# Second layer's value matmuls in two runs per block, and another order of the second expert's projection, in a two-layer transformer kernel

## The chip, the cores and the metric

The kernel runs on one core of one Trainium2 chip. The metric is device time in microseconds (us) from launch to end. A core has five engines with instruction queues of their own: TensorE (PE, its weight loads PEld), VectorE (DVE), ScalarE (ACT), GpSimd (POOL) and SyncE (SP), which here issues nearly all transfers. They meet at semaphores only.

## The reference, cut to what matters

```python
x = L0_attn_x                                  # (4, 512, 128) float32
xn = _layernorm(x)
x = x + _L0_attn_ref(xn, ...) + _L0_ffn_ref(xn, ...)   # causal softmax attention, 16 heads of 8;
                                               # router: best 2 of 8 experts, silu(gate) * up, down
xn = _layernorm(x)
x = x + _L1_attn_ref(xn, ...) + _L1_ffn_ref(xn, ...)   # attention over the 64 best keys; fp4 linear layers

# _L1_attn_ref, per batch and head
key_scores = x @ Wks + bks
masked = where(causal, key_scores, -inf)
top_k_idx = minimum(top_k(masked, 64), pos)
logits = q . k[top_k_idx] / sqrt(8)
out = softmax(logits) . v[top_k_idx]
return out @ Wo.T + bo
```

## The kernel before

Everything for one batch (512 tokens in four blocks of 128) stays in on-chip memory. The program makes five turns, called T0 to T4 here. T0 works on layer 0 of batch 0, T1 to T3 on layer 0 of batch i beside layer 1 of batch j = i - 1 (and the first steps of batch i + 1), T4 on layer 1 of batch 3. The order of the steps in a turn is written out by hand: `schedule()` returns one list of named steps (`last_schedule()` that of the last turn), and each engine's program walks through the same list and issues what its own part of a named step is. So the list sets the order inside each engine, and semaphores set the order between them. A step in which an engine has no part leaves no trace in its program.

The first half of a turn with both layers is the expert phase. For each of 8 experts: `expert_in0` (TensorE L763, gate and up projection, in two halves of two token blocks; ScalarE's silu L1611 belongs to it), `expert_mul0` (VectorE L1332, product), `expert_turn0` (TensorE L690 into `o_ps`, four transposes; ScalarE's copy to `hT`), `expert_out0` (TensorE L782, down projection). The steps of the second layer's chain are put between them by `CHAIN`, whose numbers are half experts: `xT1` (transposes of xn, L690 into `scores`, copied by ScalarE to `xext`), `in1` (key scores L860 and queries L861), `values_in1`, `turn_scores1` (transposes of the key scores), four steps `ahead1` on VectorE (which key stands ahead of which, L1350 to L1359), `ranks1` (TensorE L883), and on to the masks. Ahead of it all: `statistics1` and `normalize1` (VectorE L1258). GpSimd's part of `statistics1` is `deviation` (L1812) and then the addition of the output bias to `x1b` (L1821), which waits for x1 and for the store of the batch before.

The second half has the attention of the second layer. Score tiles are computed twice: queries by keys for the row maxima (`score1`, `max1`), and keys by queries for the exponentials (`exp1` 0 to 10, TensorE L981 to L990, ScalarE L1663). The negated maxima come into the second product as extra rows of `qs`: VectorE splits them, TensorE transposes them (`turn_maxima1`), ScalarE copies them to `negT`, and SyncE stacks them with three transfers (L626); this is done in two parts, the second for blocks 2 and 3. The exponentials of block 2 are `exp1` 5 to 7, those of block 3 `exp1` 8 to 10. `values1` multiplies a block's probabilities by its values (TensorE L1010, own keys, weights of 16 columns at four column positions) and, in blocks 1 to 3, by the gathered ones (L1016, weights of 64 columns at two positions), into all 512 columns of `o_ps`, one bank. A float32 matmul appears as two instructions in the trace. After it come `copy_out1` (ScalarE), `turn_out1` (TensorE) and `divide1` (VectorE). `score0`/`max0`, the maxima tiles of the first layer (TensorE L809 and L811, VectorE L1342), are filled in between these steps by the constants `MAX0_...`; in this part they use the banks `u_ps` and `y_ps` in turn, so that each waits for the reduction of the tile two before it.

Of the kernel before, what the change touches and what calls it, by code (L numbers as in the profile page):

```python
# [22 lines left out]
EXPERTS = 8  # L23
# [24 lines left out]
def shape_constants():  # L48
# [21 lines left out]
    for k, a in f.items():  # L70
# [26 lines left out]

CHAIN = (("xT1", 0), ("in1", 1), ("values_in1", 1), ("turn_scores1", 1), (("ahead1", 0), 2),  # L100
# [8 lines left out]
MAX0_LEAD = 2  # L109
MAX0_NEGATE = 1  # L110
MAX0_TURN = (1, 0, 1, 2)
MAX0_SECOND = 3
MAX0_BY_EXP = (1, 3, 3, 2, 1, 0, 0, 0, 1, 0, 0)
MAX0_OUT = (1, 4)
MAX0_BY_FFN = (2, 2, 0, 0)
# [14 lines left out]


BESIDE = sum(MAX0_BY_HALF)
EARLY = BESIDE + MAX0_LEAD + MAX0_NEGATE + sum(MAX0_TURN) + MAX0_SECOND + sum(MAX0_BY_EXP)


def schedule(max0_by_half, first=False):
# [8 lines left out]
    def add(*names):  # L145
        order.extend((name, None) if isinstance(name, str) else name for name in names)

    def maxima0(count):
        for _, k in zip(range(count), tiles0):
            add(("score0", k), ("max0", k))  # L150
# [5 lines left out]


    add("statistics1", ("expert_mul0", (0, 0)), ("expert_mul0", (0, 1)), "normalize1")
    for e in range(EXPERTS):
        for half in range(2):  # L160
            if e < EXPERTS - 1:
                add(("expert_in0", (e + 1, half)), ("expert_mul0", (e + 1, half)))
            add((("expert_turn0", "expert_out0")[half], e))
            add(*[name for name, at in CHAIN if at == 2 * e + half])
            maxima0(max0_by_half[2 * e + half])
            maxima1(MAX1_BY_HALF[2 * e + half])
    add("moe0")
# [9 lines left out]
    for n, (t, g) in enumerate(EXP_TILES1):  # L177
        maxima1(MAX1_BY_EXP[n])
        if n == 4:
            add(("negate1", 1))  # L180
        add(("exp1", n))
        maxima0(MAX0_BY_EXP[n])
        if n == QUANTIZE_AT:
            add("quantize1")
        if n in VALUES_AT:
            add(("values1", VALUES_AT.index(n)))
        if t and g == 8:
            add(("copy_out1", t - 1))
        if t and g is None:
            add(("turn_out1", t - 1), ("divide1", t - 1))  # L190
        if n == 4:

            add(("turn_maxima1", 1), ("values1", 1))
            maxima0(MAX0_SECOND)
    maxima0(EARLY - sum(name == "score0" for name, _ in order))
    add(("values1", NB - 1), ("copy_out1", NB - 1))
# [82 lines left out]
def build(nc, ins, out, debug=None):  # L279
    CAT, _ = shape_constants()  # L280
    with ExitStack() as ctx:
# [10 lines left out]
        def at(signal, b, k):  # L292

            return b * per_batch[signal.name] + k
# [9 lines left out]
        def max_bank(n, first):  # L304
# [3 lines left out]
            if n < BESIDE:  # L308
                return score_banks[2 + n % 2]
            if n < EARLY:  # L310
                return (u_ps, y_ps[:, :])[(n - BESIDE) % 2]
# [373 lines left out]
        def _(pe):  # L685
# [310 lines left out]
            def values1(b, t):  # L996

                tiles = [n for n, (u, _) in enumerate(EXP_TILES1) if u == t]
                pe.wait_ge(exp_done[1], at(exp_done[1], b, tiles[-1] + 1))
                if t == 0:  # L1000
                    pe.wait_ge(times_done, at(times_done, b, 2))
                    pe.wait_ge(neg_copied[1], at(neg_copied[1], b, 1))
                else:
                    pe.wait_ge(o_copied[1], at(o_copied[1], b, t))
                    if t == 1:
                        pe.wait_ge(neg_copied[1], at(neg_copied[1], b, 2))
                for g in range(4):
                    for k in range(4):
                        h = 4 * g + k
                        last = nc.tensor.matmul(o_ps[32 * k:32 * k + VW, blk(g)], vaug[1][:, t, h, :],  # L1010
                                                probs[tiles[h // 8] % RING][:, P * (h % 8):P * (h % 8) + P],
                                                start=True, stop=True, tile_position=(0, 32 * k))
                    for k in ((0, 2) if t else ()):

                        h = 4 * g + k
                        last = nc.tensor.matmul(o_ps[32 * k:32 * k + 2 * GW, blk(g)],  # L1016
                                                vgath[:, t - 1, h:h + 2, :].rearrange("p h v -> p (h v)"),
                                                probs[tiles[2] % RING][:, P * (h // 2):P * (h // 2) + P],
                                                start=False, stop=True, tile_position=(0, 32 * k), skip_group_check=True)
                last.then_inc(pv_done[1], 1)  # L1020
# [754 lines left out]
        def _(pool):  # L1775
# [34 lines left out]
            def deviation(b, l):  # L1810
                pool.wait_ge(var_ready[l], at(var_ready[l], b, 1))
                nc.gpsimd.tensor_tensor(rstd[l][:, :], var[l][:, :], cf("minus_half"), ALU.pow).then_inc(rstd_ready[l], 1)  # L1812

            def turn(i, j, following):
                for name, b, k in active(i, j, following):
                    if name == "statistics1":
                        deviation(b, 1)
                        pool.wait_ge(x1_ready, at(x1_ready, b, 1))
                        if b:
                            pool.wait_ge(stored, at(stored, b - 1, 16))  # L1820
# [49 lines left out]
```

## Time and profile before

| | |
|---|---|
| median of three runs | 659.07 us (657.35 to 660.85) |
| the profiled execution | 658.38 us |
| its span, first to last instruction | 656.7 us |
| TensorE matmuls busy | 543.1 us, 83% |
| VectorE busy | 452.9 us, 69% |
| ScalarE busy | 272.0 us, 41% |
| GpSimd busy | 118.6 us, 18% |
| mean granted TensorE clock | 0.927 of full |

A row of the timeline gives start, duration, engine, line, operation, tiles written and read, shapes and count; idle time of the engine ahead of it and what ended that stand in square brackets. Rows of several instructions run from the first start to the last end. In the profiled execution the turns with both layers begin at about 110, 258 and 403 us, the last one at about 546.

### The profile page before, as it was taken

What the parts mean: (1) busy time and instruction counts of PE and PEld (TensorE: products, weight loads), DVE (VectorE), ACT (ScalarE), POOL (GpSimd) and SP (SyncE); (2) the same over time, 40 slices, a digit from 0 to 9 for tenths busy, and PEclk for the clock granted to TensorE, in tenths of its full rate; (3) what the DMA queues carried; (4) which work ended last, traced back from release to release, by engine and by line L of the source; (5) the groups of instructions that cost most, each with busy time, mean ns of one, the idle gap of its engine ahead of it and who ended that gap; (6) DMA issues with size and microseconds to landing.
All of it is one profiled execution on the core that took longest, in us unless ns stands there. A gap on an engine that the chain in (4) does not pass through costs nothing.

```text
span 656.7 us, 11602 instructions
## 1 busy us (share of the span) xinstructions
PE 543.1 (83%) x4469; PEld 352.1 (54%) x4469; DVE 452.9 (69%) x1148; ACT 272.0 (41%) x508; POOL 118.6 (18%) x214
## 2 busy tenths in 40 slices
PE   4895887897899798897898897997898795768686
PEld 3685335675556346675556345775556253445443
DVE  3798694689776685689866795589855555677541
ACT  4421583440343586440333694440343691311332
POOL 2600261000200163000200263000200362000200
PEclk9998597999899899999999899899999797866797
DMA  6510103033000104032000103032000000040000
GB/s 193 137 42 19 49 1 96 1 106 83 3 3 2 51 1 114 1 106 83 3 4 1 52 1 113 1 106 67 3 4 1 4 1 17 24 148 2 1 4 16
DMA packets 19830, 27.31 MB, mean 42 GB/s; under 512 B 3008, under 2 KB 18880, under 8 KB 19008
## 3 DMA queue, kind: packets, MB, share of 16 engines
q1 hardware_dynamic: 17664, 25.54, 13.2%
q10 hardware_dynamic: 2112, 1.05, 0.6%
q8 instruction: 35, 0.57, 0.4%
q14 instruction: 19, 0.16, 0.1%
HBM read 18.25 MB, written 7.93 MB: 40 GB/s over the span
## 4 chain that ended last, share of the span: by engine, by line
PE 50%; DVE 28%; ACT 8%; issue 8%; DMA 3%; POOL 1%; SPq 1%; DVEq 0%; ACTq 0%; POOLq 0%
PE o_ps L848 5%; DVE negm L1419 5%; PE gu_ps L763 4%; DVE negm L1342 4%; PE scores L831 4%; PE o_ps L1010 3%; PE scores L981 3%; PE o_ps L1016 2%; PE y_ps L782 2%; PE gu_ps L690 2%; PE scores L809 2%; PE scores L964 2%; PE scores L969 2%; ACT probs L1663 2%; ACT probs L1626 2%
## 5 line engine op out<-in xcount | busy, mean ns | idle before, releaser
L1807 POOL TENSOR_SCALAR_AFFINE_SELECT probs<-probs 128x128 f32<-128x128 f32 (+2 forms) x176 | 70.0, 405 | 138.1 <-ACT probs L1626 133.3
L1626 ACT ACTIVATE probs<-scores 128x512 f32<-128x512 f32 (+1 forms) x176 | 84.5, 574 | 18.0 <-PE scores L831 17.9
L1663 ACT ACTIVATE probs<-scores 128x1024 f32<-128x1024 f32 x44 | 44.5, 1024 | 80.5 <-PE scores L985 71.9
L1342 DVE TENSOR_REDUCE negm<-scores 128x1 f32<-128x512 f32 (+3 forms) x113 | 69.8, 665 | 11.3 <-PE scores L811 10.7
L1419 DVE TENSOR_REDUCE negm<-scores 128x4 f32<-128x768 f32 (+1 forms) x56 | 54.2, 992 | 16.1 <-PE scores L969 15.1
L763 PE MATMUL gu_ps<-wgu,xnT 128*128 128x256 f32 x224 | 60.1, 391 | 1.2 <-issue 1.2
L1833 POOL TENSOR_TENSOR probs<-probs,const 128x1024 f32<-128x1024 f32 x8 | 18.9, 2383 | 223.4 <-ACT probs L1663 223.4
L831 PE MATMUL scores<-qs,ks 99*128 99x512 bf16 (+3 forms) x256 | 51.0, 329 | 8.6 <-DVE kparts L1267 4.7
L848 PE MATMUL o_ps<-probs,vaug 128*16 128x128 f32 (+3 forms) x512 | 49.7, 486 | 1.7 <-ACT oraw L1582 1.2
L1611 ACT ACTIVATE sg<-gu_ps 128x256 f32<-128x256 f32 x56 | 21.5, 384 | 66.6 <-PE gu_ps L763 64.2
L964 PE MATMUL scores<-mask_qk,constb 128*128 128x384 bf16 (+1 forms) x112 | 42.3, 378 | 3.9 <-DVE negm L1419 3.7
L1332 DVE SCALAR_TENSOR_TENSOR hb<-sg,wtok,gu_ps 128x128 f32<-128x128 f32 x112 | 33.7, 342 | 16.7 <-ACT sg L1611 11.7
L831 PEld LDWEIGHTS scores<-qs,ks 99*128 99x128 bf16 x256 | 23.8, 105 | 39.3 <-ACT probs L1626 21.2
L1285 DVE RECIPROCAL sums<-gu_ps 128x16 f32<-128x16 f32 x32 | 8.2, 256 | 51.4 <-PE gu_ps L690 51.1
L809 PE MATMUL scores<-ks,qs 96*128 96x128 bf16 (+3 forms) x187 | 41.3, 291 | 2.5 <-DVE negm L1342 2.2
L763 PEld LDWEIGHTS gu_ps<-wgu,xnT 128*128 128x128 f32 x224 | 38.7, 192 | 7.4 <-issue 1.6
L969 PE MATMUL scores<-ks,qs 96*128 96x192 bf16 (+1 forms) x256 | 42.3, 261 | 0.0
L782 PE MATMUL y_ps<-wdown,hT 128*128 128x128 f32 x256 | 35.5, 283 | 0.0
L782 PEld LDWEIGHTS y_ps<-wdown,hT 128*128 128x128 f32 x256 | 33.5, 196 | 3.3 <-ACT hT L1582 1.8
L811 PE MATMUL scores<-constb 128*128 128x128 bf16 x187 | 33.1, 219 | 0.0
L969 PEld LDWEIGHTS scores<-ks,qs 96*128 96x128 bf16 x256 | 26.5, 109 | 11.0 <-issue 4.1
L1582 ACT ACTIVATE negT<-o_ps 48x256 bf16<-48x256 bf16 (+1 forms) x12 | 5.4, 447 | 60.1 <-PE o_ps L690 59.7
(226 smaller groups left out, 1088.5 us busy)
## 6 DMA issues: line engine op xcount, KB each, us to landing
dq<-qparts SPq DMA_DIRECT2D x8, 384.0 KB, 2.5
qs<-dq SPq DMA_DIRECT2D x8, 384.0 KB
dk<-kparts SPq DMA_DIRECT2D x4, 528.0 KB, 2.9
ks<-dk SPq DMA_DIRECT2D x4, 528.0 KB
qs<-dq SPq DMA_DIRECT2D x8, 256.0 KB
dk<-kparts SPq DMA_DIRECT2D x4, 384.0 KB, 2.5
ks<-dk SPq DMA_DIRECT2D x4, 384.0 KB
ks<-dk SPq DMA_DIRECT2D x4, 352.0 KB
```

The source lines that it names most:

```text
L763: last = nc.tensor.matmul(gu_bank(e)[:, 256 * t:256 * t + 256], xnT[:, blk(t)], wgu[:, e, :], start=True, stop=True)
L782: last = nc.tensor.matmul(y_ps[:, blk(t)], hT[:, blk(t)], wdown0[:, e, :], start=(e == 0 and t == 0), stop=(e == EXPERTS - 1 and t == NB - ...
L809: nc.tensor.matmul(tile[:, kw * k:kw * k + kw], qs[0][0:KROWS, h, blk(qb)], ks[0][0:KROWS, h, 0:kw], start=True, stop=False)
L831: last = nc.tensor.matmul(tile, ks[0][0:MROWS, h, blk(kb)], qs[0][0:MROWS, h, kb * P:T], start=True, stop=True)
L848: last = nc.tensor.matmul(o_ps[r:r + VW, kb * P:T], vaug[0][:, kb, h, :], half_probs(n)[:, w * k:w * k + w], start=(kb == 0), stop=(kb == ...
L964: nc.tensor.matmul(part, cb("ident"), mask_qk[:, first:first + width].unsqueeze(1).broadcast_to([P, per, width]), start=True, stop=False)
L969: last = nc.tensor.matmul(part[:, k, :], qs[1][0:KROWS, h, blk(t)], ks[1][0:KROWS, h, first:first + width], start=False, stop=(k == per - 1))
L1342: nc.vector.tensor_reduce(negm[0][:, qb, heads[0]:heads[0] + k], src, AX.X, ALU.max, negate=True).then_inc(max_done[0], 1)
L1419: nc.vector.tensor_reduce(negm[1][:, t, heads[0]:heads[0] + k].rearrange("p (a h) -> p a h", a=2), src.rearrange("p a (h s) -> p a h s", s ...
L1626: nc.scalar.activation(half_probs(n)[:, 0:w], score_banks[n % 4][:, 0:w], ACT.Exp, scale=SCALE).then_inc(exp_done[0], 1)
L1663: nc.scalar.activation(probs[n % RING][:, :], scores[SCORE_TILES1.index(("exp1", n)) % 2][:, :], ACT.Exp, scale=SCALE).then_inc(exp_done[1 ...
L1807: nc.gpsimd.affine_select(diagonal, diagonal, [[0, len(heads)], [1, P]], ALU.is_ge, 0.0, base=0, channel_multiplier=-1).then_inc(later_zer ...
```

## The change

`values1` issues all 16 heads' narrow matmuls of a block first and then the eight wide ones, instead of four and two in each of four groups; the start flag stands on the matmuls of group 0 alone. In `schedule()`, two of the three maxima tiles behind `values1` of block 1 go ahead of it. The second expert's projection and product (both halves) go ahead of the first expert's transposes; the first expert's down projection goes behind `turn_scores1` and the first `ahead1`, which moves from half expert 2 to 1. On GpSimd, the bias addition is hung on the name `ranks1` instead of `statistics1`.

```diff
-CHAIN = (("xT1", 0), ("in1", 1), ("values_in1", 1), ("turn_scores1", 1), (("ahead1", 0), 2),
+CHAIN = (("xT1", 0), ("in1", 1), ("values_in1", 1), ("turn_scores1", 1), (("ahead1", 0), 1),
...
-MAX0_SECOND = 3
+MAX0_BEFORE_VALUES = 2
+MAX0_SECOND = 1
...
     add("statistics1", ("expert_mul0", (0, 0)), ("expert_mul0", (0, 1)), "normalize1")
+    for half in range(2):
+        add(("expert_in0", (1, half)), ("expert_mul0", (1, half)))
     for e in range(EXPERTS):
         for half in range(2):
-            if e < EXPERTS - 1:
+            if 0 < e < EXPERTS - 1:
                 add(("expert_in0", (e + 1, half)), ("expert_mul0", (e + 1, half)))
-            add((("expert_turn0", "expert_out0")[half], e))
+            if half == 0:
+                add(("expert_turn0", e))
+            elif e:
+                add(("expert_out0", e))
             add(*[name for name, at in CHAIN if at == 2 * e + half])
+            if (e, half) == (0, 0):
+                add(("expert_out0", 0))
...
-            add(("turn_maxima1", 1), ("values1", 1))
+            add(("turn_maxima1", 1))
+            maxima0(MAX0_BEFORE_VALUES)
+            add(("values1", 1))
             maxima0(MAX0_SECOND)
...
-                                                start=True, stop=True, tile_position=(0, 32 * k))
-                    for k in ((0, 2) if t else ()):
-
+                                                start=(g == 0), stop=True, tile_position=(0, 32 * k),
+                                                skip_group_check=True)
+                for g in (range(4) if t else ()):
+                    for k in (0, 2):
                         h = 4 * g + k
                         last = nc.tensor.matmul(o_ps[32 * k:32 * k + 2 * GW, blk(g)],
...
                     if name == "statistics1":
                         deviation(b, 1)
+                    elif name == "ranks1":
                         pool.wait_ge(x1_ready, at(x1_ready, b, 1))
```

## Rows read from the trace of the kernel before

**Rows 1.** Page, the chain that ended last, shares of the span by line.

```profile
PE o_ps L848 5%; DVE negm L1419 5%; PE gu_ps L763 4%; DVE negm L1342 4%; PE scores L831 4%; PE o_ps L1010 3%; PE scores L981 3%; PE o_ps L1016 2%; PE y_ps L782 2%; PE gu_ps L690 2%; PE scores L809 2%; PE scores L964 2%; PE scores L969 2%; ACT probs L1663 2%; ACT probs L1626 2%
```

**Rows 2.** Timeline, T2, TensorE in value matmuls of block 1: start, us, engine, line.

```profile
331.40 0.41 PE L1010 MATMUL o_ps<-probs,vaug 128*16 128x128 f32 x8 [0.56 <-ACT negT L1582]
...
331.74 0.44 PE L1016 MATMUL o_ps<-probs,vgath 128*64 128x128 f32 x4
...
332.11 0.41 PE L1010 MATMUL o_ps<-probs,vaug 128*16 128x128 f32 x8
...
334.25 0.34 PE L809 MATMUL y_ps<-ks,qs 96*128 96x384 bf16 x1
```

**Rows 3.** Timeline, T2, TensorE in value matmuls of block 0 and behind.

```profile
323.52 1.07 PE L1010 MATMUL o_ps<-probs,vaug 128*16 128x128 f32 x32
...
324.52 0.34 PE L964 MATMUL scores<-mask_qk,constb 128*128 128x384 bf16 x1
```

**Rows 4.** Timeline, T2, TensorE ahead of block 3's value matmuls.

```profile
346.60 0.65 PE L690 MATMUL gu_ps<-const,oraw 128*128 128x128 f32 x4 [0.37 <-ACT oraw L1582]
...
347.51 0.41 PE L1010 MATMUL o_ps<-probs,vaug 128*16 128x128 f32 x8 [0.26 <-ACT probs L1663]
```

**Rows 5.** Timelines of T1, T2, T3 and T4, TensorE comes to `exp1` 5.

```profile
189.65 0.38 PE L981 MATMUL scores<-mask_kq,constb 128*128 128x512 bf16 x1
...
335.36 0.28 PE L809 MATMUL y_ps<-ks,qs 96*128 96x256 bf16 x1 [0.50 <-DVE negm L1342]
...
335.71 0.38 PE L981 MATMUL scores<-mask_kq,constb 128*128 128x512 bf16 x1
...
482.35 0.38 PE L981 MATMUL scores<-mask_kq,constb 128*128 128x512 bf16 x1
...
630.95 0.38 PE L981 MATMUL scores<-mask_kq,constb 128*128 128x512 bf16 x1 [1.17 <-DMA qs<-negT]
```

**Rows 6.** Line L626 in T1, T2, T3: issues (ns, first and last start), landings.

```profile
L626 SPq DMA_DIRECT2D qs<-negT x3: 502/591/1405, 185.2 to 186.4; - x3
...
DMA to landing us min/median/max: 2.2/2.7/2.9
...
L626 SPq DMA_DIRECT2D qs<-negT x3: 503/590/592, 331.3 to 332.5; - x3
...
DMA to landing us min/median/max: 1.8/1.9/3.1
...
L626 SPq DMA_DIRECT2D qs<-negT x3: 502/591/591, 477.9 to 479.1; - x3
...
DMA to landing us min/median/max: 1.8/1.9/1.9
```

**Rows 7.** Timeline, T2, start of the second layer's chain on TensorE, one ScalarE copy.

```profile
262.54 0.66 PE L690 MATMUL o_ps<-const,hb 128*128 128x128 f32 x4 [0.85 <-DVE hb L1332]
...
264.69 0.66 PE L690 MATMUL scores<-const,xn 128*128 128x128 f32 x4 [1.49 <-DVE xn L1258]
...
265.18 1.03 PE L763 MATMUL gu_ps<-wgu,xnT 128*128 128x256 f32 x4
...
265.38 0.60 ACT L1582 ACTIVATE xext<-scores 128x512 f32<-128x512 f32 x1 [1.55 <-PE scores L690]
...
266.94 1.02 PE L860 MATMUL scores<-xext,wks 128*128 128x512 f32 x2
...
278.80 0.50 PE L883 MATMUL scores<-constb,ahead 128*128 128x1 bf16 x14 [0.30 <-DVE ahead L1359]
```

**Rows 8.** Timeline, T2, GpSimd's addition beside VectorE's xn, and xn of layer 0.

```profile
262.52 1.26 POOL L1821 TENSOR_TENSOR x1b<-x,bo 128x512 f32<-128x512 f32 x1
...
262.59 2.05 DVE L1258 TENSOR_SCALAR xn<-x,mv,rstd 128x128 f32<-128x128 f32 x4
...
352.44 1.11 DVE L1258 TENSOR_SCALAR xn<-xs,mv,rstd 128x128 f32<-128x128 f32 x4
```

**Rows 9.** Stretch of T3: busy time of each engine, granted TensorE clock (PEclk), DMA.

```profile
410.30:413.70 3.40, 3.40 (x14) 3.09 (x13) 0.61 (x2) 0.98 (x2) 0.00 (x0) 0.51 0.00 0
```

More of the change, by code:

```diff
@@ L132 @@
 BESIDE = sum(MAX0_BY_HALF)
-EARLY = BESIDE + MAX0_LEAD + MAX0_NEGATE + sum(MAX0_TURN) + MAX0_SECOND + sum(MAX0_BY_EXP)
+EARLY = BESIDE + MAX0_LEAD + MAX0_NEGATE + sum(MAX0_TURN) + MAX0_BEFORE_VALUES + MAX0_SECOND + sum(MAX0_BY_EXP)
 def schedule(max0_by_half, first=False):
```

## The prediction

> **What bounds the kernel now.** I read the page first for the chain of work that ended last, then the timeline around the changed steps, then waits and landings of the one transfer that lies there. The page's chain is spread thin: TensorE holds half of it and no line more than 5%. What matters is that both lines of the second layer's value matmuls stand in it, L1010 with 3% and L1016 with 2% [rows 1]. TensorE binds where these run, with VectorE and ScalarE close behind; so each place has to be read for itself. The value matmuls of blocks 1 to 3 run in T1 to T4, twelve times; the expert and chain order matters in T1 to T3.
>
> **Value matmuls in two runs.** Now each of the four groups of heads issues eight narrow matmuls (16 columns of weights, four side by side) and then four wide ones (64 columns). From start to start the narrow part takes 331.74 - 331.40 = 0.34 us, the wide part 332.11 - 331.74 = 0.37, and a block 334.25 - 331.40 = 2.85 [rows 2]. The reader is to see that this is not work but change of form: block 0 has no wide part, and its 32 narrow ones and the change to the next form take 324.52 - 323.52 = 1.00 [rows 3], where four of the mixed ones would take 1.36. With r for two of the eight narrow rows' steps and x for the change, 8r + x = 1.00 and 2r + x = 0.34 give r = 0.11 and x = 0.12. For the wide ones I know only 2w + y = 0.37. If w is also 0.11 (both stream 128 elements), y = 0.15 and eight rows in a run take 1.03; if w is the 0.17 by which the last wide matmul of four starts after the first (0.44 us for four, less some 0.27 of one [rows 2, 3]), y = 0.03 and they take 1.39. A block then costs 1.00 + 1.03 = 2.03 or 1.00 + 1.39 = 2.39: it saves 0.82 or 0.46. I take 0.82, since a step of 0.17 comes right behind a change, when no weights can have been loaded ahead, and the narrow rows with as many moving elements step by 0.11. The other end stays in the range. No matmul is added or dropped; the start flag on group 0 alone changes none of their sizes.
>
> The Trainium skill speaks against this value (TensorE: Matmul & The Clock Gate, The mechanism): a weight load overlaps a running matmul only if the two use different row groups, which column tiles do not. By it the wide rows would keep their step of 0.17 and the sum below would be 2.9 us poorer.
>
> Where the saving counts: of blocks 2 and 3 all of it. In block 2 TensorE comes to its matmuls without a wait, and what follows waits for them in line: the next exponentials, the copy of the output on ScalarE, its transposes (0.37 us waiting for that copy), and block 3, which waits 0.26 for the last exponentials; these in turn came from TensorE [rows 4]. Behind block 3 the copy, transposes and division wait for it too. 4 turns x 2 blocks x 0.82 = 6.6 us (3.7 at the other end).
>
> **Block 1 and the two maxima tiles ahead of it.** Here it is otherwise. TensorE waits 0.56 us for the copy of the negated maxima, runs the 2.85 us, two maxima tiles, waits 0.50 for VectorE's reduction before the third, and comes to `exp1` 5 at 335.71 [rows 2, 5]. The two tiles, about 0.23 each, fill the first wait; their reductions then run beside the value matmuls, so the second wait goes. TensorE would be 0.46 + 0.50 + 0.82 = 1.8 us earlier, at 333.9. But `exp1` 5 also need the maxima stacked by SyncE, three transfers that start behind the same copy and are not touched. What ends last is then their landing. In T4, without maxima tiles, it does so already: TensorE waits 1.17 us for it, until 630.95 [rows 5]. The third landing (the median of the three in T1, the longest in T2) is at 186.4 + 2.7 = 189.1 in T1, 332.5 + 3.1 = 335.6 in T2 and 479.1 + 1.9 = 481.0 in T3 [rows 6]; with some 0.1 for the start that allows a gain on the old starts 189.65, 335.71 and 482.35 of 0.4, 0.0 and 1.2, and none in T4. Sum 1.6 us. If all landings took 1.9, it would be 1.2 in each of T1 to T3 and at most T4's wait, 1.2: 4.8; if all took 3.1, nothing. I take the landings as they are. If VectorE were late for the two tiles, they would hold the value matmuls up, but the bank of the first is free and that of the second waits for a reduction that ends before it; the delay is under 0.1 us and lies in front of the same landing, so it costs nothing. VectorE's order is not changed by the tiles.
>
> **Second expert's projection ahead, first expert's output behind.** TensorE stands 0.85 us before the first expert's transposes. The second half projection, four matmuls, now runs behind the transposes of xn together with the first expert's down projection; both take 266.94 - 265.18 = 1.76, so about 0.88 each [rows 7]. The half projection fits into the 0.85. With both gone, the key-score projection no longer starts at 266.94 but when ScalarE's copy is there: its end, 265.38 + 0.60, and a start give 266.05, 0.89 earlier. The chain up to the transposes of the key scores keeps its length. Behind it now stands the down projection, 0.88: the third expert's projection starts where it did, because the 0.85 us hole that was filled has opened again in front of the key scores. What is left is VectorE's side. The first block of "ahead" now runs in VectorE's idle time ahead of the third expert's product and not between its halves, so the last block ends earlier and the 0.30 us that TensorE waits for it at the ranks [rows 7] shrinks. VectorE's products still wait for ScalarE and TensorE in turn, so I take 0.2 of the 0.30. 3 x 0.2 = 0.6 us. Bounds: the whole 0.9 by which the chain starts earlier, 2.7 in all, and a loss of 0.3 a turn, 0.9 in all, should the hole be wider than what was filled. In T0 there is no chain; its reordered steps end in front of a transfer, and I cost them at nothing.
>
> **The bias addition.** It does not move. GpSimd's program holds only the deviation, this addition, the zeroing and the scaling of probabilities; between "statistics1" and "ranks1" in the order no step gives it anything, and its own wait (on x1) is over by then. It issues the same instructions in the same sequence. So it still runs beside the normalization: 1.26 us on GpSimd at 262.52, and VectorE's four xn take 2.05, against 1.11 where GpSimd is idle [rows 8]. Effect nothing. The Trainium skill (GPSIMD Engine Reference) says that GpSimd shares its memory interfaces with VectorE and that instructions with two inputs in SBUF contend as well; by it a true move beside "ahead" would give back a part.
>
> **Sum.** 6.6 + 1.6 + 0.6 = 8.8 us. The profiled execution took 658.38 us (span 656.7, 1.7 around it), the median of the three runs is 0.7 above it. 658.4 - 8.8 = 649.6, and on the scale of the median 650.3.
>
> **The rivals.** (a) The wide rows keep their step: 8 x 0.46 = 3.7 for 6.6, time 653.2. For it, the one step that the trace shows; against it, the narrow rows. Chance 0.15. (b) The landings are quick: 3.2 more, 647.1. The slow ones came in three turns of four, so 0.12. (c) The chain really moves both engines: 2.1 more, 648.2; against it, that TensorE has hardly a gap there. 0.08. (d) The addition does move and frees the normalization: 4 x 0.94 = 3.8 more, 646.5; only if the program is not as I read it, 0.02. (e) The clock. TensorE's granted clock fell to half from 410.3 to 413.7, right behind an idle stretch [rows 9], and everything on it took twice as long: up to 1.7 us lost. The change makes two idle places, before `exp1` 5 (up to 1.7 us, 2.0 in T4) and behind the transposes of xn (0.7). One to three more such stretches give 652 to 655.4: chance 0.15. (f) Slower than before: the same with a stretch and its repetition in every turn. Against 8.8 us of gain, 3.3 us of loss needs 12.1 us, or eight stretches at up to 1.7 each, two in each of T1 to T4; with the eighth it decides, at 650.3 + 13.6 = 663.9. The kernel has such idle places now and few fall into a slow stretch: 0.03. The forecast has the rest, 0.45.
>
> **How the numbers follow.** 0.5% is 3.3 us, about what a measurement of this kernel can tell from no change, so faster means under 655.8. All of (a) to (d), the forecast and most of (e) are that: 0.88. (a) and (e) together, or landings at their slowest besides, end within the bound: 0.09. Slower: 0.03. Low end: (b) and part of (c), 645.5. High end: (a) with one slow stretch and no gain in block 1, 653.2 + 1.7 + 1.6 = 656.5; cut to 656.0 for its small chance.
>
> **What would show it.** Of the profile after: narrow matmuls in runs of 32 and wide ones in runs of 16, a block in 2.0 us; TensorE's fifth exponentials waiting for the stacked maxima in every turn; no wait for VectorE in front of the third tile; the key-score projection 0.9 us earlier behind the transposes of xn, yet the third expert's projection at the same distance; xn still 2.05 us with GpSimd's addition beside it. Wrong would make it: blocks of 2.4 us, a saving of blocks 2 and 3 that reappears as a wait before the last exponentials, or new stretches at half the clock.

## The result and the profile after

The changed kernel took **648.93 us** (median of four executions, 645.47 to 652.97) against 659.07 before: ratio **0.9854, 95% interval 0.9811 to 0.9898**. The forecast was 650.3, in a range of 645.5 to 656.0. The profiled execution took 647.86 us, its span is 646.1 against 656.7, so 10.6 us of span went; the mean granted clock is 0.927 in both traces. Six further executions of the same kernel in a later session had a median of 645.31. A ratio is formed from the fast executions of both kernels and need not be the quotient of the medians beside it.

The page of the changed kernel, its shares and the start of the chain by line (lines moved down by about ten; L1020 and L1027 are the narrow and wide value matmuls, [rows 1] has the chain before):

```profile
PE 535.4 (83%) x4469; PEld 357.5 (55%) x4469; DVE 454.1 (70%) x1148; ACT 272.2 (42%) x508; POOL 117.7 (18%) x214
...
PE 49%; DVE 28%; ACT 8%; issue 8%; DMA 4%; POOL 1%; SPq 1%; ACTq 0%; DVEq 0%; POOLq 0%
PE gu_ps L773 5%; DVE negm L1430 5%; PE o_ps L858 4%; DVE negm L1353 4%; PE scores L841 4%; PE scores L991 3%; PE y_ps L792 3%; PE scores L974 2%; PE gu_ps L700 2%; PE scores L819 2%; PE scores L979 2%; PE o_ps L1020 2%; DMA qs<-negT 2%; ACT probs L1674 2%; PE scores L995 2%
```

The wide value matmuls have left the front of the chain, the narrow ones fell from 3% to 2%, and a DMA has come in, the stacking of the maxima (`qs<-negT`).

**Value matmuls.** Timeline of the changed kernel, T1, TensorE, block 1 up to `exp1` 5 (start, us, engine and line; compare [rows 2, 5]):

```profile
182.70 1.07 PE L1020 MATMUL o_ps<-probs,vaug 128*16 128x128 f32 x32
183.70 0.85 PEld L1027 LDWEIGHTS o_ps<-probs,vgath 128*64 128x64 f32 x16 [0.21 <-issue]
183.70 1.09 PE L1027 MATMUL o_ps<-probs,vgath 128*64 128x128 f32 x16
184.72 0.28 PE L819 MATMUL y_ps<-ks,qs 96*128 96x256 bf16 x1
...
186.47 0.38 PE L991 MATMUL scores<-mask_kq,constb 128*128 128x512 bf16 x1 [1.24 <-DMA qs<-negT]
```

One run of 32, one of 16, and the weight loads of the wide ones (PEld, 0.85 us in all) lie beside their matmuls. The narrow part takes 183.70 - 182.70 = 1.00 us, as in block 0 before [rows 3], the wide one 184.72 - 183.70 = 1.02, the block 2.02 us where it took 2.85. The wait for VectorE ahead of the third maxima tile (0.50 [rows 5]) is gone; in its place stands one of 1.24 us for the stacked maxima. The other turns have the same wait, at the same line:

```profile
330.81 0.38 PE L991 MATMUL scores<-mask_kq,constb 128*128 128x512 bf16 x1 [1.38 <-DMA qs<-negT]
...
472.13 0.38 PE L991 MATMUL scores<-mask_kq,constb 128*128 128x512 bf16 x1 [0.54 <-DMA qs<-negT]
...
618.66 0.38 PE L991 MATMUL scores<-mask_kq,constb 128*128 128x512 bf16 x1 [1.81 <-DMA qs<-negT]
```

**The start of the second layer's chain.** Timeline of the changed kernel, T2, VectorE, TensorE and GpSimd from the addition to x on (compare [rows 7, 8]):

```profile
254.28 0.69 DVE L1518 TENSOR_TENSOR x<-y_ps,x 128x512 f32<-128x512 f32 x1 [2.61 <-PE y_ps L737]
...
257.67 1.26 POOL L1833 TENSOR_TENSOR x1b<-x,bo 128x512 f32<-128x512 f32 x1
...
257.69 0.66 PE L700 MATMUL o_ps<-const,hb 128*128 128x128 f32 x4
257.74 2.05 DVE L1269 TENSOR_SCALAR xn<-x,mv,rstd 128x128 f32<-128x128 f32 x4
...
259.84 0.66 PE L700 MATMUL scores<-const,xn 128*128 128x128 f32 x4 [1.49 <-DVE xn L1269]
...
260.33 1.06 PE L792 MATMUL y_ps<-wdown,hT 128*128 128x128 f32 x8
...
261.23 1.08 PE L870 MATMUL scores<-xext,wks 128*128 128x512 f32 x2
...
272.98 0.50 PE L893 MATMUL scores<-constb,ahead 128*128 128x1 bf16 x14
```

Three things are to be seen. GpSimd's addition still stands beside xn, which still takes 2.05 us. The transposes of xn still wait 1.49. And behind them comes the **down projection** (L792, eight matmuls, 260.33), only then the key-score projection (L870). The prediction and the section on the change ahead of it say that this down projection goes behind `turn_scores1` and `ahead1`. That is a misreading of the schedule: for (e, half) = (0, 0) the names of `CHAIN` with place 0 are added first, that is `xT1` alone, and then `expert_out0`; `in1` has place 1 and comes in the next half. Only the half projection has left its place between the transposes of xn and the chain.

**Where the 10.6 us went.** Distances between starts in the two traces, us: the addition to x to the key-score projection; that to the ranks (L883 before, L893 after); the ranks to block 1; block 1 to `exp1` 5; `exp1` 5 to block 2; block 2 to block 3; block 3 to the next addition to x (in T4 to the end). A block stands for the first of its value matmuls. Wherever a distance to or from `exp1` 5 is given, here and below, the mark is the start of its first exponential on ScalarE (L1663, L1674), which comes 1.09 us behind TensorE's first matmul of it, the one in the rows above.

| | x to chain | chain to ranks | ranks to block 1 | block 1 to `exp1` 5 | to block 2 | block 2 to 3 | behind block 3 |
|---|---|---|---|---|---|---|---|
| T1 before / after | 8.00 / 7.14 | 11.86 / 11.75 | 53.98 / 52.65 | 5.40 / 4.86 | 4.29 / 4.29 | 6.42 / 5.60 | 57.68 / 56.83 |
| T2 | 7.81 / 6.95 | 11.86 / 11.75 | 52.61 / 53.92 | 5.40 / 5.00 | 4.29 / 4.29 | 6.42 / 5.60 | 56.60 / 54.98 |
| T3 | 9.27 / 6.94 | 12.05 / 11.75 | 52.61 / 53.61 | 5.40 / 4.15 | 4.29 / 4.30 | 6.42 / 5.60 | 55.05 / 54.23 |
| T4 | 7.38 / 7.37 | 10.42 / 10.42 | 59.87 / 59.64 | 5.17 / 4.98 | 5.85 / 8.97 | 6.43 / 6.34 | 12.35 / 11.08 |

Ahead of T1's addition to x lie 111.50 us before and 111.16 after. Block 2's saving stands in "block 2 to 3" and block 3's in "behind block 3"; each is 0.82 wherever the clock is the same (T1 and T3), and I count 6.6 in all. Block 1 gives 0.54 + 0.40 + 1.25 + 0.19 = 2.4. The order of the experts gives 0.86 + 0.11 = 0.97 in T1 and T2; T3's pair has 1.5 us more ahead of the chain, since before's half-clock stretch of [rows 9] lies there, so I count 3 x 0.97 = 2.9. That makes 11.9. The rest, 1.3 us the other way, I put down to the clock: T4's 8.97 for 5.85 alone is 3.1 us and its 6.34 for 5.60 another 0.7; against them stand the half-clock stretches of before, as in T3's 9.27 and T2's 56.60 (372.8 to 376.2 at PEclk 0.50). Between the ranks and block 1 such stretches cost before 1.3 us in T1 (164.6 to 168.0) and the changed kernel 1.3 in T2 (306.0 to 309.4) and 1.0 in T3 (449.4 to 452.8), all at 0.50. Two windows in T4, changed kernel, from TensorE's `exp1` 5 on and the half-clock stretch itself (busy time of each engine, PEclk, DMA share, GB/s):

```profile
618.66:627.63 8.97, 8.34 (x56) 5.63 (x57) 0.60 (x2) 4.10 (x6) 0.00 (x0) 0.58 0.00 0
620.05:630.29 10.24, 9.61 (x80) 6.38 (x77) 1.15 (x3) 4.82 (x7) 0.00 (x0) 0.50 0.01 2
```

### The profile page after: what moved, and what is told of

Read it like the earlier page. It is cut to its first block, busy times and chain, and to the rows that moved or that the text cites. A ratio compares the mean times of both kernels' runs of the same rounds, so it can differ in the third digit from the quotient of the medians.

```text
span 646.1 us, 11602 instructions
## 1 busy us (share of the span) xinstructions
PE 535.4 (83%) x4469; PEld 357.5 (55%) x4469; DVE 454.1 (70%) x1148; ACT 272.2 (42%) x508; POOL 117.7 (18%) x214
## 4 chain that ended last, share of the span: by engine, by line
PE 49%; DVE 28%; ACT 8%; issue 8%; DMA 4%; POOL 1%; SPq 1%; ACTq 0%; DVEq 0%; POOLq 0%
PE gu_ps L773 5%; DVE negm L1430 5%; PE o_ps L858 4%; DVE negm L1353 4%; PE scores L841 4%; PE scores L991 3%; PE y_ps L792 3%; PE scores L974 2%; PE gu_ps L700 2%; PE scores L819 2%; PE scores L979 2%; PE o_ps L1020 2%; DMA qs<-negT 2%; ACT probs L1674 2%; PE scores L995 2%
## 5 line engine op out<-in xcount | busy, mean ns | idle before, releaser
L1674 ACT ACTIVATE probs<-scores 128x1024 f32<-128x1024 f32 x44 | 44.6, 1024 | 78.8 <-PE scores L995 69.6
L1353 DVE TENSOR_REDUCE negm<-scores 128x1 f32<-128x512 f32 (+3 forms) x113 | 69.8, 664 | 9.3 <-PE scores L821 8.6
L773 PE MATMUL gu_ps<-wgu,xnT 128*128 128x256 f32 x224 | 58.7, 388 | 1.2 <-issue 1.2
L858 PE MATMUL o_ps<-probs,vaug 128*16 128x128 f32 (+3 forms) x512 | 48.3, 474 | 1.7 <-ACT oraw L1593 1.5
L792 PE MATMUL y_ps<-wdown,hT 128*128 128x128 f32 x256 | 34.7, 279 | 0.7 <-ACT hT L1593 0.7
L792 PEld LDWEIGHTS y_ps<-wdown,hT 128*128 128x128 f32 x256 | 32.4, 192 | 3.7 <-ACT hT L1593 2.5
L991 PE MATMUL scores<-mask_kq,constb 128*128 128x512 bf16 x64 | 25.4, 397 | 6.5 <-DMA qs<-negT 5.0
```

What stands on the lines that cost most here:

```text
L773: last = nc.tensor.matmul(gu_bank(e)[:, 256 * t:256 * t + 256], xnT[:, blk(t)], wgu[:, e, :], start=True, stop=True)
L792: last = nc.tensor.matmul(y_ps[:, blk(t)], hT[:, blk(t)], wdown0[:, e, :], start=(e == 0 and t == 0), stop=(e == EXPERTS - 1 and t == NB - ...
L858: last = nc.tensor.matmul(o_ps[r:r + VW, kb * P:T], vaug[0][:, kb, h, :], half_probs(n)[:, w * k:w * k + w], start=(kb == 0), stop=(kb == ...
L1353: nc.vector.tensor_reduce(negm[0][:, qb, heads[0]:heads[0] + k], src, AX.X, ALU.max, negate=True).then_inc(max_done[0], 1)
L1674: nc.scalar.activation(probs[n % RING][:, :], scores[SCORE_TILES1.index(("exp1", n)) % 2][:, :], ACT.Exp, scale=SCALE).then_inc(exp_done[1 ...
```

## The experiments

The theory after the result: A, change of form in the value matmuls, fewer of them; B, block 1 with the two maxima tiles ahead of it, bound by the landing of the stacked maxima; C, the order of the experts worth 0.97 a turn, by the down projection's real place; D, GpSimd's addition not moved at all. Rivals: that A, B and C overlap so that some of them give nothing; that the saving comes from the changed start flag rather than from the runs; that the 0.97 comes from `ahead1`; that something other than the landing holds `exp1` 5.

### Each part alone

**two_runs_only**: the kernel before with the new loops in `values1`.

```diff
-                                                start=True, stop=True, tile_position=(0, 32 * k))
-                    for k in ((0, 2) if t else ()):
-
+                                                start=(g == 0), stop=True, tile_position=(0, 32 * k),
+                                                skip_group_check=True)
+                for g in (range(4) if t else ()):
+                    for k in (0, 2):
```

> Only the value matmuls of the changed kernel (narrow ones in a run of 32, wide ones in a run of 16) on the kernel before. Theory, sum of steps: blocks 2 and 3 give 0.82 us each in four turns, 6.6; block 1 gives what the landing of the stacked maxima leaves, 0.4 + 0.0 + 0.8 = 1.2; time 659.1 - 7.8 = 651.3. Rival, the clock: the steps are shorter in the timeline but stretches at half the clock fall otherwise and the time is anywhere between 648 and 657.

Measured: median 650.36, ratio 0.9868 (0.9834 to 0.9903), that is 8.7 us. Block 2 to block 3 takes 5.60 in each turn; block 1 to `exp1` 5 5.31, 4.97, 4.57 and 4.95. By the profile A, the part tried here, is worth 6.6 for blocks 2 and 3 and 0.09 + 0.43 + 0.83 + 0.22 = 1.6 for block 1. Timeline of two_runs_only, T2:

```profile
332.32 1.07 PE L1010 MATMUL o_ps<-probs,vaug 128*16 128x128 f32 x32 [0.56 <-ACT negT L1583]
...
335.46 0.28 PE L809 MATMUL y_ps<-ks,qs 96*128 96x256 bf16 x1 [0.50 <-DVE negm L1343]
...
336.21 0.38 PE L981 MATMUL scores<-mask_kq,constb 128*128 128x512 bf16 x1 [0.24 <-DMA qs<-negT]
```

Both waits are in it: the old one for VectorE, and behind it already 0.24 for the landing.

**tiles_ahead_only**: the kernel before with two of the three maxima tiles ahead of block 1.

```diff
-MAX0_SECOND = 3
+MAX0_BEFORE_VALUES = 2
+MAX0_SECOND = 1
...
-            add(("turn_maxima1", 1), ("values1", 1))
+            add(("turn_maxima1", 1))
+            maxima0(MAX0_BEFORE_VALUES)
+            add(("values1", 1))
             maxima0(MAX0_SECOND)
```

> Only the two maxima tiles ahead of block 1's value matmuls. Theory: the wait of 0.56 and the wait of 0.50 in front of the third tile go in T1 to T3, but `exp1` 5 then waits for the landing of the stacked maxima: 0.4 + 0.0 + 1.0 = 1.4 us at most, time 657.7, same within what can be measured. Rival: the tiles hold the value matmuls up, and the copy of their output and `exp1` 7 behind it come later, 0.5 us a turn, 660.6.

Measured: 656.67, ratio 0.9968 (0.9936 to 1.0), some 2.1 us. Block 1 to `exp1` 5 takes 5.18, 5.09, 4.28 and 4.67, together 0.22 + 0.31 + 1.12 + 0.50 = 2.2 us less than before. So A gives 1.6 here, B 2.2, and both together not 3.7 but 2.4: they share one bound. T4's shares are not the edits' work: no maxima tile stands there, and order_only, which changes nothing in this part, has 4.67 in T4 too, for the median of the three landings is 2.39 us in it where before had 2.9. In T1 to T3 alone it is 1.35 and 1.65, and together 2.19.

**order_only**: the kernel before with the new order of the experts and `ahead1` 0 in half expert 1, the rest of the schedule's part of the diff.

```diff
+    for half in range(2):
+        add(("expert_in0", (1, half)), ("expert_mul0", (1, half)))
...
-            if e < EXPERTS - 1:
+            if 0 < e < EXPERTS - 1:
                 add(("expert_in0", (e + 1, half)), ("expert_mul0", (e + 1, half)))
-            add((("expert_turn0", "expert_out0")[half], e))
+            if half == 0:
+                add(("expert_turn0", e))
+            elif e:
+                add(("expert_out0", e))
             add(*[name for name, at in CHAIN if at == 2 * e + half])
+            if (e, half) == (0, 0):
+                add(("expert_out0", 0))
```

> Only the order of the expert phase (second expert's projection ahead, first expert's down projection behind the transposes of xn, first ahead step earlier). Theory from the traces of both kernels: the second half projection fills TensorE's hole before the first expert's transposes, the down projection alone fills the hole behind the transposes of xn, and the chain and all behind it come 0.85 + 0.1 us earlier in each of T1 to T3 and 0.3 in T0: 3.2 us, time 655.9. Rival, the step as predicted: only the wait at the ranks shrinks, 0.6 us, time 658.5.

Measured: 654.68, ratio 0.9952 (0.9928 to 0.9976), 3.2 us. The addition to x to the chain takes 7.14, 6.94, 6.95, chain to ranks 11.75; the distances between the blocks stand as before, but for T4's. The 0.97 a turn is this part's own. T0 shows no gain from it, against the 0.3 expected: the first addition to x, which ends it, starts at 111.87 in this trace and at 111.50 before. The three parts alone add up to 1.32 + 0.32 + 0.48 = 2.1%; the full change has 1.5% in its first session and 1.8% in the second.

### The order, further

**out_late**: the changed kernel with the down projection where the prediction had thought it.

```diff
-            if (e, half) == (0, 0):
+            if (e, half) == (0, 1):
                 add(("expert_out0", 0))
```

> The changed kernel with the first expert's down projection where my prediction had put it by mistake: behind the transposes of the key scores and the first ahead step. Theory: the hole behind the transposes of xn is then empty (0.7 to 0.9 us) and the down projection's 0.89 stands in front of the third expert's projection, so 0.85 us in each of T1 to T3 are given back, time 648.9 + 2.5 = 651.4, and the distance from x's addition to the ranks' matmuls is 19.6 us for 18.7. Rival: the earlier chain is worth as much to VectorE as the hole costs TensorE, time 648.9.

Timeline of out_late, T2, TensorE:

```profile
260.86 0.66 PE L700 MATMUL scores<-const,xn 128*128 128x128 f32 x4 [1.50 <-DVE xn L1269]
262.20 1.12 PE L870 MATMUL scores<-xext,wks 128*128 128x512 f32 x2 [0.69 <-ACT xext L1593]
...
265.63 0.63 PE L700 MATMUL scores<-const,srow 128*128 128x128 f32 x4 [0.37 <-ACT qparts L1646]
266.10 1.06 PE L792 MATMUL y_ps<-wdown,hT 128*128 128x128 f32 x8
```

In the trace of out_late the hole opens: TensorE waits 0.69 us for ScalarE's copy, and the down projection, which the changed kernel does within that time, costs its 0.89 (266.99 - 266.10) behind the transposes of the key scores. x to chain is 6.90 for 6.95, chain to ranks **12.68** for 11.75: the order I had costed gives back 0.88 a turn. Against before it would have gained 7.81 + 11.86 - 6.90 - 12.68 = 0.09 a turn, less still than the 0.2 I took for it. The median, 649.22 (0.9853, 0.98 to 0.9905), is 3.9 us above the changed kernel's 645.31 of the same session; 3 x 0.88 = 2.6 of it is this.

**ahead_back**: the changed kernel with the first block of "ahead" back in half expert 2.

```diff
-         (("ahead1", 0), 1)
+         (("ahead1", 0), 2)
```

> The changed kernel with the first ahead step back where it was, between the halves of the third expert's product. Theory: it is worth what TensorE's wait at the ranks shrank by, 0.11 us from the key scores to the ranks (11.86 for 11.75). Rival: VectorE cannot keep up, because TensorE reaches the third expert earlier than before, and the stretch gets 0.5 us or more longer.

A single execution, 647.02 us. Chain to ranks takes 11.92 for 11.75. So `ahead1`'s place is worth 0.17 a turn; without its move, chain to ranks would have gone from 11.86 before to 11.92. The 0.86 ahead of the chain is the experts' order alone.

### The addition on GpSimd

**addition_moved**: the changed kernel, with a wait that really holds the addition back until the ranks.

```diff
                     elif name == "ranks1":
                         pool.wait_ge(x1_ready, at(x1_ready, b, 1))
+                        pool.wait_ge(rank_psum, at(rank_psum, b, 1))
```

> The changed kernel with the bias addition really moved: GpSimd waits for the ranks' matmuls (a semaphore) before it adds. Theory: the four xn take 1.1 us for 2.05 in T1 to T4, and TensorE waits for them: 4 x 0.94 = 3.8 us, time 648.9 - 3.8 = 645.1. Rival, the contention moves with the addition: VectorE's steps behind the ranks (copy of ranks, picks) get longer by as much, and since VectorE is on the path there, the gain is given back, 648.9.

Timeline of addition_moved, T2:

```profile
256.38 1.11 DVE L1269 TENSOR_SCALAR xn<-x,mv,rstd 128x128 f32<-128x128 f32 x4
...
257.55 0.66 PE L700 MATMUL scores<-const,xn 128*128 128x128 f32 x4 [0.56 <-DVE xn L1269]
...
271.09 0.68 DVE L1276 TENSOR_TENSOR qf<-qf,qparts 128x512 f32<-128x512 f32 x1
271.33 1.58 POOL L1834 TENSOR_TENSOR x1b<-x,bo 128x512 f32<-128x512 f32 x1 [14.98 <-PE scores L893]
...
271.81 1.38 DVE L1277 CAST qparts<-qf 128x512 bf16<-128x512 f32 x1
```

xn takes 1.11 us, and x to chain falls from 6.95 to 6.01. The same time comes back further on: the cast of the query's parts stands beside the addition now and takes 1.38 us, where it took 0.43, and from the ranks to VectorE's addition that ends the expert phase (`x<-y_ps,xs`, L1503) it takes 24.97 for 24.01. In T4 the addition meets six small instructions instead (`hf`, L1380), which take 2.03 us for 1.07; the gain ahead of the chain (6.44 for 7.37) seems to be kept there all the same, since ranks to block 1 takes what it takes in addition_later, where the addition meets nothing in T4 (59.79 and 59.78). The contention moves with the addition. The Trainium skill (GPSIMD Engine Reference, its table of the engine) says that GpSimd shares its memory interfaces with VectorE, when that runs in a 2-port mode or reads two SBUF inputs: the trace agrees as far as it goes, with 0.43 to 1.38 and 1.11 to 2.05 us; which mode these were in it doesn't show. The subtraction ahead of the cast, which has two inputs in SBUF (L1276), keeps its 0.68 us; there it is GpSimd's own instruction that is longer, 1.58 for 1.26. Median 645.93, 0.9832 (0.9787 to 0.9878).

**addition_later**: the same with a later place, behind TensorE's last projection of keys that follows the ranks (`k_psum[1]`).

```diff
                         pool.wait_ge(x1_ready, at(x1_ready, b, 1))
+                        pool.wait_ge(k_psum[1], at(k_psum[1], b, 1))
```

> The changed kernel with the bias addition held until the keys' projection (GpSimd waits for its semaphore), where VectorE reduces from PSUM. Theory, the contention costs only where VectorE reads or writes two operands in on-chip memory at once: xn takes 1.1 us and no other step gets longer, 4 x 0.94 = 3.8 us, time 645.1; the cast of the queries' middle part, which took 1.38 us beside the addition in the kernel with the addition at the ranks, is back at 0.43. Rival: it finds another step of VectorE to lengthen, T1 to T3 give nothing, only T4 0.9: time 648.0.

Timeline of addition_later, T2:

```profile
258.87 1.11 DVE L1269 TENSOR_SCALAR xn<-x,mv,rstd 128x128 f32<-128x128 f32 x4
...
274.31 0.43 DVE L1277 CAST qparts<-qf 128x512 bf16<-128x512 f32 x1
...
281.72 1.27 POOL L1834 TENSOR_TENSOR x1b<-x,bo 128x512 f32<-128x512 f32 x1 [22.88 <-issue]
```

Beside the addition VectorE reduces score tiles now (L1353, two of them, 1.29 us here and without the addition). x to chain is 6.90, 6.01, 6.01 and 6.44 in T1 to T4, against 7.14, 6.95, 6.94 and 7.37; ranks to the addition that ends the expert phase stays 24.01. That is 0.24 + 0.94 + 0.93 + 0.93 = 3.0 us, all of it kept (T1 has little, since there TensorE starts the second half of the first projection 1.18 us late by itself, "issue", and comes last). Median 643.0, 0.9713 (0.9651 to 0.9774). In this trace T2's `exp1` 5 falls to half clock (its rows take 0.63 for 0.38), which is where part of the gain went in the profiled execution.

### Block 1 and the landing

**one_stack**: the changed kernel, the maxima stacked in one transfer of 48 rows instead of three of 16.

```diff
-                for a in range(SPLITS):
-                    sp.dma_start(qs[l][KROWS + a:KROWS + a + 1, :, tokens],
-                                 negT[l][H * a:H * a + H, tokens]).then_inc(neg_stacked[l], 16)
+                sp.dma_start(qs[l][KROWS:KROWS + SPLITS, :, tokens], negT[l][:, tokens]).then_inc(neg_stacked[l], 16)
```

> The changed kernel with the negated maxima stacked by one transfer of 48 rows in place of three of 16 (both layers). Theory, `exp1` 5 is bound by the last landing: the last landing comes 1.2 us earlier by the two issues saved, and up to 2.4 where a landing was slow, until TensorE's own work binds; 1.4 + 1.5 + 0.7 + 1.8 = 5.4 us in T1 to T4 and 1 us more in layer 0, time 642.5. Rival: one transfer with three times the rows lands 2 us later after its issue than one of the three, little is gained, time 648.

The transfer's line in T1, changed kernel (duration of an issue in ns, minimum, median and maximum, first and last start; landing):

```profile
L636 SPq DMA_DIRECT2D qs<-negT x3: 503/590/1292, 182.6 to 183.8; - x3
...
DMA to landing us min/median/max: 2.2/2.6/2.8
```

The same line in T1, one_stack:

```profile
L635 SPq DMA_DIRECT2D qs<-negT x1: 737/737/737, 182.6 to 182.6; - x1
```

And the timeline of one_stack, TensorE at `exp1` 5 in T1, T2, T3 and T4:

```profile
185.41 0.38 PE L989 MATMUL scores<-mask_kq,constb 128*128 128x512 bf16 x1 [0.21 <-DMA qs<-negT]
...
328.68 0.38 PE L989 MATMUL scores<-mask_kq,constb 128*128 128x512 bf16 x1 [0.30 <-DMA qs<-negT]
...
471.88 0.38 PE L989 MATMUL scores<-mask_kq,constb 128*128 128x512 bf16 x1 [0.20 <-DMA qs<-negT]
...
618.74 0.38 PE L989 MATMUL scores<-mask_kq,constb 128*128 128x512 bf16 x1 [0.71 <-DMA qs<-negT]
```

Both kernels issue the first one at 182.6. With three, the last starts at 183.8 and `exp1` 5 at 186.47; with one, 2.8 us behind 182.6, at 185.41. Block 1 to `exp1` 5 falls to 3.82, 3.92, 3.81 and 3.88 from 4.86, 5.00, 4.15 and 4.98: 1.04 + 1.08 + 0.34 + 1.10 = 3.6 us. Nothing but the stacking was changed, so the landing was the bound, in every turn; the waits of 0.2 to 0.7 show that it still is, and that is why the 5.4 us expected are not reached. The edit changes layer 0 as well, and there one transfer is no gain. TensorE waits for that stacking once, in T3; in the changed kernel and in one_stack:

```profile
502.20 1.04 PE L841 MATMUL scores<-qs,ks 99*128 99x512 bf16 x4 [2.12 <-DMA qs<-negT]
```

```profile
502.21 1.21 PE L839 MATMUL scores<-qs,ks 99*128 99x512 bf16 x4 [2.39 <-DMA qs<-negT]
```

From the first issue (498.77 and 498.52) that is 3.4 us with three transfers and 3.7 with one. The pieces are larger there: `negT` has 512 tokens a row for layer 0 and 256 for layer 1. Median 640.75, 0.9724 (0.9675 to 0.9773), 4.6 us under the changed kernel of the same session; what lies over 3.6 is not explained.

**changed_again**: the changed kernel as it is, beside these.

> The changed kernel itself once more, as the measure for the other three of this group. Every theory: the same steps in the timeline as in its first trace, and a ratio to the kernel before of 0.985 within its interval; where the stretches at half the clock fall may differ, and the span with it by 1.7 us for each of 3.4 us in which TensorE sets the pace.

645.31, 0.9818 (0.9765 to 0.9872), span 643.3. Its T4 is the control for the clock. `exp1` 5 in T4, and the stretch behind it, of changed_again:

```profile
620.16 0.38 PE L991 MATMUL scores<-mask_kq,constb 128*128 128x512 bf16 x1 [1.80 <-DMA qs<-negT]
```

```profile
620.19:630.28 10.09, 9.22 (x120) 6.42 (x120) 1.27 (x4) 5.04 (x8) 0.00 (x0) 1.00 0.01 2
```

The same wait of 1.80 us as in the first trace (1.81), and behind it ten microseconds at full clock, where the first had half. `exp1` 5 to block 2 is 5.85 again.

### Runs or start flag

**pairs_of_groups**: the changed kernel, `values1` in two pairs of groups: 16 narrow, 8 wide, 16 narrow, 8 wide. The start flag stands on group 0 as in the change.

```diff
-                for g in range(4):
-                    for k in range(4):
+                for pair_of in ((0, 1), (2, 3)):
+                    for g in pair_of:
+                        for k in range(4):
...
-                for g in (range(4) if t else ()):
-                    for k in (0, 2):
+                    for g in (pair_of if t else ()):
+                        for k in (0, 2):
```

> The changed kernel with the value matmuls in four runs a block: narrow ones of two groups, their wide ones, and again. Theory, the cost is that of the change of form (0.12 us behind narrow, 0.15 behind wide matmuls, four or two rows' steps of 0.11 between): a block takes 2 x (4 x 0.11 + 0.12 + 4 x 0.11 + 0.15) = 2.30 us, where the kernel before takes 2.85 and the changed one 2.02. Rival, the start flag on group 0 alone is what makes the matmuls faster, not the runs: 2.0 us, as in the changed kernel.

Timeline of pairs_of_groups, T1, block 1:

```profile
187.46 0.63 PE L1021 MATMUL o_ps<-probs,vaug 128*16 128x128 f32 x16
188.02 0.66 PE L1028 MATMUL o_ps<-probs,vgath 128*64 128x128 f32 x8
188.61 0.63 PE L1021 MATMUL o_ps<-probs,vaug 128*16 128x128 f32 x16
189.17 0.66 PE L1028 MATMUL o_ps<-probs,vgath 128*64 128x128 f32 x8
189.76 0.28 PE L819 MATMUL y_ps<-ks,qs 96*128 96x256 bf16 x1
```

A block takes 189.76 - 187.46 = 2.30 us, between 2.02 and 2.85 and as expected. Its parts give the prediction's four unknowns once more, with full and half runs: narrow 8r + x = 1.00 and 4r + x = 0.56, so r = 0.11 and x = 0.12; wide 8w + y = 1.02 and 4w + y = 0.59, so **w = 0.108**, y = 0.16. Two more changes, one each way, cost 0.28, with the start flag as in the changed kernel. It is the number of changes, not the flag. A single execution took 650.66 us at a clock of 0.929.

### Both improvements together

**both_best**: one_stack and addition_later on the changed kernel.

```diff
+                        pool.wait_ge(k_psum[1], at(k_psum[1], b, 1))
...
-                for a in range(SPLITS):
...
+                sp.dma_start(qs[l][KROWS:KROWS + SPLITS, :, tokens], negT[l][:, tokens]).then_inc(neg_stacked[l], 16)
```

> The changed kernel with both finds of the earlier runs: the negated maxima stacked by one transfer, and the bias addition held until the keys' projection. Theory, the two gains lie in different stages and add: from x's addition to the key scores 6.0 us for 6.9 in T2 and T3, from block 1's value matmuls to the exponentials of `exp1` 5 3.8 us for 4.2 to 5.0; 3.8 + 4 = 7.8 us less than the changed kernel's 645.3 to 648.9, time 639. Rival: what is saved comes back as more stretches at half the clock, time 643.

637.2, ratio **0.9689** (0.9651 to 0.9727) to before, with the landing's and the addition's gains both in the stages (3.83, 3.89, 3.90, 3.87 to `exp1` 5; 6.90, 6.01, 6.01, 6.44 to the chain). It is 8.1 us under changed_again, which ran in another session, where 3.6 + 3.0 = 6.6 were to be had; the rest is within what executions of one kernel differ by (632.67 to 640.14).

## Why the prediction held, and where it didn't

- **Value matmuls.** Right in mechanism and size. The step of the wide rows was the open term; I took 0.11 from the narrow ones, and it is 0.108, so rival (a), a step of 0.17, falls; what led me to it was the first step behind a change. The block takes 2.02 for 2.03, and blocks 2 and 3 hand on 0.82 each without a wait taking it up. The rule of the Trainium skill (TensorE: Matmul & The Clock Gate, The mechanism) that a weight load overlaps a running matmul only where row groups differ isn't borne out here when it is taken by itself: the wide rows' loads lie beside their matmuls (0.85 us of loads in a run of 1.09), and wide rows in a run step as fast as the narrow ones. The same section also lets a load go ahead that targets the background weight buffer; whether that is what happened the trace doesn't show.
- **Block 1.** The bound was named right, the landing of the stacked maxima, and one_stack shows it. The size was 2.4 for 1.6, since landings differ from trace to trace: T2's longest took 3.1 us in [rows 6] and 2.7 here. T4's 0.19 was put at none, rightly, since landings alone move it by 0.5 from trace to trace. Rival (b), landings of 1.9 in all turns, occurred in T3 alone.
- **Order of the experts.** The term that failed: 0.6 us forecast, 2.9 measured. The step was not a duration but the place of the down projection: I read the test for (0, 0) as if it stood behind the names of place 1. Filling the 0.85 us hole with the second half projection was right, and so was the down projection's length of 0.89. But it did not leave the place behind the transposes of xn, where ScalarE copies xext in the meantime, so the hole that I had seen opening again in front of the key scores did not open. What I had priced is out_late, and there it does open (0.69). Rival (c), "the chain really moves", gave 2.1 more and is what happened: 2.3.
- **The addition.** Right: the same instructions in the same sequence, xn 2.05 us. Naming a step in another place of a program does nothing unless another instruction or wait lies between the two. The forecast's remark that a true move beside `ahead` would give back a part was not tried at that place; at the ranks, addition_moved gave back all of it, 0.96 for 0.94 a turn in T2 and T3.
- **The clock.** Rival (e) looked to the new idle places. The changed kernel's first trace has a half-clock stretch right behind one, 3.1 us dearer; changed_again has the same idle time and none. So the wait alone doesn't bring it on. What decides it stays open.
- **The sum.** 8.8 forecast; 11.9 by the traces without the clock, 10.6 in the profiled spans, 9.6 by the ratio of 0.9854 and 12.0 by that of changed_again. The mechanism of the two large terms was right, but that 648.93 lies within 1.4 of the forecast is partly luck: the order of the experts gave 2.3 more than its term and block 1 0.8 more, and the clock took 1.3 of it away. The later session's median of 645.31, beside 658.09 for the kernel before, lies just under the low end of 645.5.

## What to carry to other kernels

Here matmuls of two forms cost a fixed amount for each change between them, 0.12 us behind the narrow and 0.16 behind the wide ones: compare a run of one form with the mixed loop, and order by form where PSUM allows it. Before pricing an order written out by hand, write down the sequence that it gives, step by step, and put the durations on that; a hole on one engine is worth filling only with work that leaves no other hole. And when a wait goes and a DMA's landing comes last in its place, look at how the transfer is issued: of three small ones, two issues were on the path in layer 1. One large transfer isn't always the better one, as layer 0 shows, so read both.

## What the hardware showed that I had not expected

- GpSimd's addition of 1.26 us costs VectorE the same 0.95 us whether it meets four normalizations (2.05 for 1.11), a cast (1.38 for 0.43) or six small comparisons (2.03 for 1.07), and itself takes 1.58 where it meets a subtraction and the cast. Beside the two reductions of scores in addition_later it cost nothing visible (1.27, and 1.29 for them).
- In layer 1, three small transfers from one source end later than one with all their rows by about the time that the two extra issues take (182.6 to 183.8, 1.2 us): `exp1` 5 came 1.04 to 1.10 us later in three turns, and 0.34 in T3, where all three landed within 1.9. In layer 0, with twice the tokens a row, it is the one transfer that ends later, by 0.3.
- Executions of one kernel differ in time and in their mean granted clock, and only roughly together: the four of the changed kernel took 645.47 at a mean of 0.935, 647.86 at 0.927, 650.01 at 0.919 and 652.97 at 0.920, but changed_again has 645.03 at 0.922 and at 0.934. What a half-clock stretch costs depends on where it falls. A gain of 3 us can be read in the stages of a trace, at equal clock, long before it stands out of the medians.
